# Graph attention and mixture of experts: the next group's scores and local softmax between the eighth and ninth spread

## What was changed

VectorE's order becomes: eight spreads of a group, then the flags, scores and local softmax of the next one, then the last four spreads, then join and divide of the next. The hot table moves behind divide (for the last two groups it is made early, with their flags). TensorE's steps stand after quads 1, 3, 7, 10 and 11. The last two groups have an order of their own, and the ninth group's near scores are made right after the eighth's alphas are turned.

```diff
--- before.py
+++ after.py
@@ -1111,12 +1111,12 @@
                     m = pe.transpose(to[:, k, :, :], buf_X[0:H * chunks, k * BLK:(k + 1) * BLK], ident[0:H * chunks, 0:H * chunks])
                 m.then_inc(alphaT_done, 1)
 
-            def group(g, quad, slot, ring, size, nxt, steps):
+            def group(g, quad, slot, ring, size, nxt, steps, near_at=1, ahead_of_far=0):
 
                 turn, pieces, factors, alphas = steps
 
                 def softmax_step(done):
-                    if done == min(turn, 1):
+                    if turn and done == near_at:
                         near_scores(g + 1, quad + size // QUAD, kb_of(nxt), chunks_of(nxt))
                     if done == turn:
                         turn_scores(g + 1, kb_of(nxt))
@@ -1126,6 +1126,8 @@
                         return_pieces(g + 1)
                     if done == alphas:
                         turn_alpha(g + 1, kb_of(nxt), chunks_of(nxt))
+                        if nxt == GROUPS - 2:
+                            near_scores(GROUPS - 1, first_of[GROUPS - 1] // QUAD, kb_of(GROUPS - 1), chunks_of(GROUPS - 1))
 
                 is_far = pe.value_load(far[0:1, bass.ds(g, 1)], min_val=0, max_val=2 * NS)
                 with pe.If(is_far < 1):
@@ -1155,6 +1157,10 @@
                                 .then_inc(block_done, 1)
                         softmax_step(q + 1)
                 with pe.Else():
+                    far_steps = sorted({n for n in (*steps, near_at) if turn and n})
+                    for done in far_steps:
+                        if done <= ahead_of_far:
+                            softmax_step(done)
                     before_g = pe.value_load(far_before[0:1, bass.ds(g, 1)], min_val=0, max_val=NB)
                     with pe.Fori(0, size // 2) as s:
                         for e in range(2):
@@ -1180,8 +1186,9 @@
                                                   start=False, stop=True, skip_group_check=True)
                                     pe.drain().then_inc(extra_done, 1)
                             pe.drain().then_inc(far_done, 1)
-                    for done in sorted({n for n in (*steps, min(turn, 1)) if n}):
-                        softmax_step(done)
+                    for done in far_steps:
+                        if done > ahead_of_far:
+                            softmax_step(done)
 
             pe.wait_ge(near_ready, 1)
             near_scores(0, 0, GROUP_KB, CHUNKS)
@@ -1192,13 +1199,15 @@
             per_group = GB // QUAD
             with pe.Fori(0, LOOPED // 2) as pair:
                 for j in range(2):
-                    group(2 * pair + j, pair * (2 * per_group) + j * per_group, slot_of(j * GB), j * per_group % SPREAD_RING, GB, 0, (5, 9, 12, 12))
-            steps_of = {WHOLE - 1: (5, 8, 12, 12), WHOLE: (2, 6, 8, 8), GROUPS - 1: (0, 0, 0, 0)}
+                    group(2 * pair + j, pair * (2 * per_group) + j * per_group, slot_of(j * GB), j * per_group % SPREAD_RING, GB, 0, (3, 7, 10, 11), ahead_of_far=7)
+            steps_of = {WHOLE: (2, 6, 8, 8), GROUPS - 1: (0, 0, 0, 0)}
+            near_at = {WHOLE: None}
+            ahead_of_far = {WHOLE: 0, GROUPS - 1: 0}
             for g in range(LOOPED, GROUPS):
                 if g == GROUPS - 1:
                     pe.drain().then_inc(whole_done, 1)
                 group(g, first_of[g] // QUAD, slot_of(first_of[g]), first_of[g] // QUAD % SPREAD_RING, blocks_of(g), min(g + 1, GROUPS - 1),
-                      steps_of.get(g, (5, 9, 12, 12)))
+                      steps_of.get(g, (3, 7, 10, 11)), near_at.get(g, 1), ahead_of_far.get(g, 7))
             pe.wait_ge(in_proj_w, 16 * 2)
             pe.wait_ge(w_router_placed, 1)
             pe.wait_ge(consts_ready, 5)
@@ -1758,6 +1767,9 @@
                 link(dve.tensor_copy(ends[:, 4:5], keep[:, 0:1]))
                 link(dve.tensor_copy(ends[:, 5:6], first_mask[:, n - 1:n]))
                 link(dve.tensor_scalar(inner[:, :], ends[:, 5:6], -1.0, 1.0, ALU.mult, ALU.add))
+
+            def hots(g):
+                keep, first_mask, last_mask, hot, ends, inner = masks(g)
                 link(dve.tensor_tensor(hot[:, 0:blocks_of(g), :],
                                        ids_row.unsqueeze(1).to_broadcast([BLK, blocks_of(g), SPREAD]),
                                        dst_rel[:, first_of[g]:first_of[g + 1]].unsqueeze(2)
@@ -1878,9 +1890,9 @@
             def keep_alpha(g):
                 dve.tensor_copy(alpha[:, first_of[g]:first_of[g + 1], :], alphas_in_bank(g)).then_inc(alpha_ready, 1)
 
-            def spreads(g):
+            def spreads(g, first, last):
                 keep, first_mask, last_mask, hot, ends, inner = masks(g)
-                for q in range(blocks_of(g) // QUAD):
+                for q in range(first, last):
                     quad = first_of[g] // QUAD + q
                     if quad >= SPREAD_RING:
                         dve.wait_ge(block_done, (quad - SPREAD_RING + 1) * QUAD + 1)
@@ -1893,25 +1905,49 @@
                     if q == 0:
                         keep_alpha(g)
 
-            for g in range(GROUPS):
+            def first_half(g):
                 dve.wait_ge(near_done, g + 1)
                 if g < GROUPS - 2:
                     flags(g)
                 if g == GROUPS - 3:
-
-                    flags(GROUPS - 2)
-                    flags(GROUPS - 1)
+                    for late in (GROUPS - 2, GROUPS - 1):
+                        flags(late)
+                        hots(late)
                 scores(g)
-                local_softmax(g)
+                if g < GROUPS - 1:
+                    local_softmax(g)
+
+            first_half(0)
+            for g in range(GROUPS):
                 join_pieces(g)
                 at, cols = bound(g) if g else (0, ())
                 divide(g)
+                if g < GROUPS - 2:
+                    hots(g)
+                if GROUPS - 3 <= g < GROUPS - 1:
+                    near_hots(g + 1)
                 weigh(g)
-                rescale(g, at, cols)
-                if g + 1 < GROUPS:
-                    near_hots(g + 1)
-                dve.wait_ge(alphaT_done, g + 1)
-                spreads(g)
+                quads = blocks_of(g) // QUAD
+                if g < GROUPS - 2:
+                    rescale(g, at, cols)
+                    if g < GROUPS - 3:
+                        near_hots(g + 1)
+                    dve.wait_ge(alphaT_done, g + 1)
+                    spreads(g, 0, SPREAD_RING)
+                    first_half(g + 1)
+                    spreads(g, SPREAD_RING, quads)
+                elif g == GROUPS - 2:
+                    dve.wait_ge(alphaT_done, g + 1)
+                    spreads(g, 0, 2)
+                    rescale(g, at, cols)
+                    spreads(g, 2, 4)
+                    first_half(g + 1)
+                    spreads(g, 4, quads)
+                    local_softmax(g + 1)
+                else:
+                    rescale(g, at, cols)
+                    dve.wait_ge(alphaT_done, g + 1)
+                    spreads(g, 0, quads)
 
 
             def over_part(t):
```

## What the kernel has to compute

```python
h = (x @ W).reshape(N, H, C)                      # N = 3125, H = 8, C = 256
a_src = jnp.einsum('nhc,hc->nh', h, att_src)
a_dst = jnp.einsum('nhc,hc->nh', h, att_dst)
e = jax.nn.leaky_relu(a_src[src] + a_dst[dst], NEG_SLOPE)
m = jax.ops.segment_max(e, dst, num_segments=N)
e = jnp.exp(e - m[dst])
denom = jax.ops.segment_sum(e, dst, num_segments=N)
alpha = e / (denom[dst] + EPS)
out = jax.ops.segment_sum(h[src] * alpha[:, :, None], dst, num_segments=N).mean(axis=1) + bias
```

## The kernel as it stood

| | us |
|---|---|
| median of three runs | 954.91 (954.16 to 955.1) |
| the profiled execution, its span | 960.33, 958.6 |
| busy: TensorE, VectorE, GpSimd, ScalarE | 700.1, 639.1, 573.7, 364.5 |
| 392 gathers, L780, busy | 386.5 (986 ns each) |
| VectorE's waits for products before the last three spreads of the seventh group | 6.75, 1.57, 1.35 |
| VectorE's wait for TensorE's factors (L1105) in the eighth group | 2.29 |
| first product: seventh group, eighth, ninth | at 525.21, 572.19, 606.71 |
| near products for the ninth group (L1087), in the chain | 1.26 |
| turning the alphas of the seventh group (L1111) | 0.90 |

### One profiled run, no edit

How to read it: one execution, slowest core, us unless ns; L and a number is a source line. 1 busy time by engine, 2 the same in 40 slices (tenths; PEclk the granted TensorE clock), 3 DMA queues, 4 the chain that set the end, 5 groups by cost and what they waited for, 6 DMA issues and landing times.

```text
span 958.6 us, 16359 instructions
## 1 busy us (share of the span) xinstructions
PE 700.1 (73%) x3876; PEld 634.1 (66%) x3877; DVE 639.1 (67%) x1829; ACT 364.5 (38%) x795; POOL 573.7 (60%) x613
## 2 busy tenths in 40 slices
PE   4978506377446854567645967799999999789894
PEld 3978406366436754567645957688888877678793
DVE  6727786376583865848688577557778788745562
ACT  3301203485455633333212210035245243777663
POOL 2066777777777777777777730134054144586786
PEclk9655555797788877877777779799999999999997
DMA  9736355887877857686565664099997865577663
GB/s 315 210 93 132 108 149 170 269 287 235 260 245 232 275 180 239 199 227 182 172 169 171 175 195 154 18 363 347 357 347 262 306 229 144 126 135 118 114 94 36
DMA packets 102473, 192.59 MB, mean 201 GB/s; under 512 B 22875, under 2 KB 61070, under 8 KB 101728
## 3 DMA queue, kind: packets, MB, share of 16 engines
q0 software_dynamic: 30176, 69.02, 29.7%
q1 hardware_dynamic: 57616, 80.31, 25.9%
q10 hardware_dynamic: 14576, 42.02, 11.4%
HBM read 129.20 MB, written 64.06 MB: 202 GB/s over the span
## 4 chain that ended last, share of the span: by engine, by line
PE 37%; DVE 18%; POOL 17%; issue 12%; DMA 11%; POOLq 1%; DVEq 1%; ACT 1%; ACTq 0%; SPq 0%; PEld 0%; PEldq 0%
POOL ring L780 15%; PE banks L1217 15%; PE banks L1078 10%; DMA out<-ring 5%; PE banks L1002 4%; DMA ring<-node_table,idx 4%; PE banks L1257 2%; PE banks L1270 2%; DVE banks L1496 1%; PE banks L1087 1%; DMA ring<-in_x 1%; PE banks L988 1%; DVE arena L1888 1%; DMA stretch_table<-score_table 1%; DVE arena L1818 1%
## 5 line engine op out<-in xcount | busy, mean ns | idle before, releaser
L780 POOL DMA_INDIRECT ring<-node_table,idx x392 | 386.5, 986 | 156.1 <-issue 112.5
L1078 PE MATMUL banks<-arena,ring 128*128 128x160 f32 x1568 | 265.3, 334 | 48.0 <-DVE arena L1888 33.2
L1078 PEld LDWEIGHTS banks<-arena,ring 128*128 128x128 f32 x1568 | 252.1, 217 | 59.5 <-issue 59.1
L1359 ACT COPY arena<-banks 128x400 f32<-128x400 f32 x200 | 88.8, 496 | 325.1 <-PE banks L1078 204.7
L1217 PE MATMUL banks<-ring 128*128 128x264 f32 x544 | 124.8, 390 | 0.0
L1217 PEld LDWEIGHTS banks<-ring 128*128 128x128 f32 x544 | 104.2, 192 | 17.9
L924 POOL DMA_INDIRECT out<-ring x56 | 89.8, 1604 | 28.7 <-DMA out<-ring 16.9
L1888 DVE TENSOR_TENSOR arena<-hot,banks 128x640 f32<-128x640 f32 x84 | 64.7, 819 | 60.8 <-PE banks L1078 60.8
L1257 PEld LDWEIGHTS banks<-ring 128*128 128x128 f32 x448 | 59.1, 198 | 21.8 <-issue 6.6
L1257 PE MATMUL banks<-ring 128*128 128x128 f32 x448 | 63.0, 285 | 12.7 <-issue 4.2
L1270 PE MATMUL banks<-arena,ring 128*128 x224 | 60.9, 396 | 2.3 <-DVE ring L2181 1.5
(11 more groups left out here) (421 smaller groups left out, 1087.6 us busy)
## 6 DMA issues: line engine op xcount, KB each, us to landing
agg_table<-arena ACTq DMA_DIRECT2D x100, 400.0 KB, 3.4
ring<-agg_table SPq DMA_DIRECT2D x25, 1600.0 KB, 8.9
ring<-slot_table SPq DMA_DIRECT2D x56, 130.0 KB, 2.5
ring<-node_table,idx POOLq DMA_INDIRECT x392, 3.5
near_hot<-dst_table SPq DMA_DIRECT2D x28, 192.0 KB, 6.6
ring<-in_x SPq DMA_DIRECT2D x8, 640.0 KB, 11.4
ring<-in_L_gnn_W SPq DMA_DIRECT2D x4, 1024.0 KB, 8.7
arena<-in_L_ffn_w SPq DMA_DIRECT2D x16, 256.0 KB, 8.7
```

Source lines behind the costliest of these rows:

```text
L780: pool.indirect_dma_start(rows[:, slot_of(b), :], None, node_table, bass.IndirectOffsetOnAxis(idx[:, b:b + 1], 0)).then_inc(got[got_of(g)] ...
L1078: m = pe.matmul(columns[:, k, bass.ds(at * (UNIT * H), SPREAD * H)], lhs[:, k * P:(k + 1) * P], weights, start=False, stop=True, skip_grou ...
L1359: act.copy(stage[j][:, k * SLOTS * H:(k + 1) * SLOTS * H], views[k]).then_inc(drained, 1)
```

## Measured

The kernel now needs 0.62% more time.

| | before | changed |
|---|---|---|
| median, us | 954.50 (951.03 to 958.59, 14 runs) | 959.95 (957.88 to 963.49, 14 runs) |
| changed over before | | 1.0062, 95% interval 1.0045 to 1.0080 |
| the profiled execution, its span | 960.33, 958.6 | 960.57, 958.8 |
| last gather issued (L780) | 562.53 | 557.98 |
| first projection | 622.88 | 622.69 |

The account below looks back on a forecast made before the run. GpSimd's gathers bound the kernel up to the seventh group, then the passage of groups seven to nine to the first projection. Delays 2 + 3 = 5 us on 954.9 gave 960 us, range 954 to 966.

Parts of the forecast that it names:

- nothing is won before the seventh group: Up to the seventh of nine groups GpSimd's gathers, 20 in each 25 us, set the pace, so the change wins nothing there.
- rescale waits for every product of the group in front: Seventh group: the turn (0.9 us) and the twelfth quad (2.8, up to 4.6 cold) stand between weigh and rescale.
- The first product comes about 8 us later: Seventh group: with late spreads (3.0 us), hot table (1.16), turn and quad, its first product comes about 8 us after 525.21.
- Back come two quads less before the next scores are turned, 5.6 us. Net about 2 us late: After the seventh group's first product: two quads fewer return 5.6 us, leaving the eighth group's turn about 2 us late.
- Net about 3 us more: Eighth group: its listed costs and savings were taken to add about 3 us more delay.
- 3.0, 3.5 and 1.4 more; 2.29 and 1.3 less: Eighth group: spreads 3.0, quad and turn 3.5, near products ahead 1.4; against them factors wait 2.29, near products' old place 1.3.
- The ninth group, taken as unchanged: Ninth group: its chain was forecast to be as before, adding nothing to the sum.
- The rival, that the eighth group's scores would be turned as soon as its rows land: Eighth group: turn at about 534 rather than 544 us, kernel near 950 us; faster by over 0.2% was given 0.14.

## Looking back

### Why the prediction was right

It forecast 960 us and the kernel took 959.95. The sum was not right in every step: its net terms were off both ways, and that they met the median within 0.1 us is luck.

The main cause of the loss is one quad of products. TensorE now turns the new group's alphas after the eleventh quad of the group in front, so the twelfth stands behind that turn, and VectorE's rescale waits for it. With the alphas turned after quad 12 and all else as changed, the ratio to the kernel before fell from 1.0062 to 0.9978, some 8 us; with two quads behind the turn it rose to 1.0131. All the rest of the change together came out about even.

- That nothing is won before the seventh group, since GpSimd's gathers set the pace, was right. GpSimd issued 20 gathers in 25 us in both kernels, and the seventh group's first scores came 69.4 us ahead of the last gather before (562.53 - 493.18) and 68.7 after (557.98 - 489.32). Nor is anything lost there that counts: with the twelfth quad put back in front of the turn only for the alphas of the seventh and the eighth group, the kernel took 953.48 us, as with the quad put back for all groups (953.44 us).
- The main cause was named: rescale waits for every product of the group in front, and the twelfth quad was issued after the turn of the new alphas. The trace shows new waits of 4.67 and 3.50 us there. The quad starts at 523.87 us, behind the turn at 523.18, though its spread had been written by 507.7. TensorE works through its products in order, so a product that VectorE waits for can't pass a step that waits for VectorE. The Trainium skill states that order (page "PSUM — Partial Sum Buffer", section "Engine vs sequencer instructions": matmuls start and complete in program order), and by that the traces agree.
- "The first product comes about 8 us later": from the seventh group's first scores to its first product it was 525.21 - 493.18 = 32.0 us before and 530.59 - 489.32 = 41.3 us after, so 9.2. With the quad back in front of the turn it was 36.5 us: about half of the 9.2 is VectorE's own later work (four spreads and the hot table), the other half the quad.
- "Back come two quads less before the next scores are turned, 5.6 us. Net about 2 us late" was mis-sized. From the first product to the turn of the eighth group's scores it was 18.9 us before (544.08 - 525.21) and 9.8 after (540.36 - 530.59): 9.1 us came back, and the net was 0.1. Two quads less are only a part: TensorE also had a higher clock for the rest.

The window of TensorE's run from the first product to that turn, of the kernel before:

```profile
525.20:544.00 18.80, 18.80 (x96) 18.80 (x97) 8.93 (x14) 3.42 (x8) 14.22 (x16) 0.66 0.58 159
```

and of the changed kernel:

```profile
530.60:540.40 9.80, 9.80 (x65) 9.80 (x66) 6.10 (x10) 1.83 (x5) 7.36 (x9) 0.86 0.70 191
```

Both are busy throughout, with 96 matmuls in 18.8 us at a granted clock of 0.66 and 65 in 9.8 us at 0.86, mixes of the two levels 1.2 and 2.4 GHz. The near scores took 3.46 us before and 1.87 after, a quad 2.84 (11.35 / 4) and 2.30 (4.59 / 2). Before, TensorE had idled 6.28 and 2.92 us around the turn of the alphas; after, 6.69 and 3.05 us, with the 3.67 us quad between. With the alphas turned after quad 12, so with no quad between, it idled 4.56 and 1.75 us and the same run took 10.4 us; in the kernel that has this for the seventh and eighth group only, it idled 1.25 and 2.10 us and the run took 8.4 us. So the quad isn't needed for the higher clock; which idle time decides it wasn't tried by itself. The Trainium skill (page "TensorE: Matmul & The Clock Gate", section "What's actually happening") says that the default state is throttled and that activity releases it. The trace of the kernel before agrees: right behind the idle times, from 525.2 to 532.9 us, the granted clock was 0.50, and after unbroken work it was 1.00, from 538 to 544 us.

- "Net about 3 us more" in the eighth group was too little: from the turn of its scores to that of the ninth group's it was 35.4 us before (579.52 - 544.08) and 39.8 after (580.13 - 540.36), 4.3 more. The terms that the prediction listed for it (3.0, 3.5 and 1.4 more; 2.29 and 1.3 less) themselves add up to 4.3; "about 3" was set below them without a price for the difference, while the sum of the terms was right. In the trace the four spreads took 3.02, the near scores 1.76, the quad 3.77, and the 2.29 us wait for the factors was gone.
- The ninth group, taken as unchanged, was 0.8 us shorter (43.4 and 42.6 from its turn to the first projection). From the seventh group's scores on, the nets are 0.14, 4.33 and -0.80, together 3.7 us, where 5 was forecast; with the 0.7 us by which those scores came later they make up the 4.3 us between last gather and first projection. The medians differ by 5.5, and one profile of each kernel can't place the last 1.2 us.
- The rival, that the eighth group's scores would be turned as soon as its rows land, did not come about: its scores were added at 536.23 us, but VectorE then waited 3.28 us for TensorE, which had two quads to do before the turn. Nor did a kernel of about 950 us follow with the quad back in front of the turn. Its stretch from last gather to first projection was 57.8 us against 60.4, but the timed ratio (0.9956 to 1.0000) leaves open whether any of that gain is real.

### What to carry to other kernels

When steps of one engine are moved forward among its products, ask for each product that falls behind a step: who waits for it, and is that a wait on all products of a group? Here one quad of 3.7 us behind the turned alphas of each group cost some 8 us (1.0062 against 0.9978), while the whole new order without it brought at most 0.4%, 4 us. Look for the loss behind the point where the pace-setting engine stops, and count from there: two single profiles with spans of 958.6 and 958.8 us hid the 5.5 us between the medians here, since the gathers of the one ended 4.6 us later.

### What the runs showed of the hardware that was not expected

One more quad behind a wait can go with a loss larger than the quad itself, since TensorE's clock may be granted lower afterwards. With two quads behind the turned alphas TensorE idled 9.06 us before the turn (6.69 in the changed kernel) and 3.05 us again before the next group, as in the changed kernel. Its granted clock from 540 to 550 us was then 0.60, in the changed kernel 1.00, and two quads took 7.09 us instead of 4.59. The one quad more in the order went with 6.5 us more from the turn of the seventh group's scores to that of the eighth's (56.3 us against 49.8). The length of the idle time alone doesn't sort the cases: the kernel before idled 6.28 and 2.92 us, less than the changed one, and its clock behind that was the lower of the two (0.66 and 0.86).
